# Value products in two parts, and reciprocals of the row sums spread by transfers, in an attention kernel with a depthwise convolution

### What is the reference?

```python
def ref(x, sin, cos, mask, wq, bq, wk, bk, wv, bv, lepe_w, lepe_b, wo, bo):   # x (8, 32, 32, 768), 12 heads of 64
    q = x @ wq.T + bq
    k = (x @ wk.T + bk) * scaling
    v = x @ wv.T + bv
    lepe = conv_depthwise_5x5(v, lepe_w) + lepe_b
    qr = theta_shift(heads(q), sin, cos)      # x * cos + rotate_every_two(x) * sin
    kr = theta_shift(heads(k), sin, cos)
    qk = einsum('bnlm', qr, kr) + mask        # 1024 x 1024 per head
    out = einsum('bnlm,bnmd->bnld', softmax(qk), heads(v))
    return (merge(out) + lepe) @ wo.T + bo

y = x + ref(group_norm(x, 32 groups), ...)
```

### What does the change do?

The value products of a group come in two parts (four of eight key tiles in each), in the second and third slot of the group's round, instead of three parts. The shares of projections per slot are changed. Of VectorE's convolution taps at the end of a step, one moves from slot 16 to slot 17, behind the multiplication there. For groups 0 to 2 of a step VectorE takes the reciprocals, transposes them in 32 x 32 blocks, SyncE writes them to DRAM in four transfers and reads them back in two, broadcast over 64 partitions each, into inv_sb; the multiplication reads inv_sb. The last group keeps the products with the identity and ScalarE's copy. Semaphores and the scratch tensor r_scr come with it.

```diff
...
 
 FREE = 1
 FREE_OEV = 3
+TURN = 32
 
 UNITS = 18
-VALUE_PARTS = ((0, 3), (3, 6), (6, NK))
-SHARE = (9, 9, 9, 9, 9, 9, 6, 6, 6, 9, 5, 4, 4, 6, 0, 0, 4, 4, 0)
-SHARE_LAST = (9, 9, 9, 9, 9, 9, 4, 4, 4, 6, 2, 2, 2, 5, 2, 2, 1, 2, 0)
+VALUE_PARTS = {1: (0, 4), 2: (4, NK)}
+SHARE = (9, 9, 9, 9, 9, 9, 12, 3, 3, 9, 9, 1, 1, 8, 4, 0, 0, 4, 0)
+SHARE_LAST = (9, 9, 9, 9, 9, 9, 7, 3, 2, 6, 4, 1, 1, 5, 3, 1, 1, 2, 0)
 
 
 def group_ends(share):
...
         mask_sb = sb("mask_sb", [P, NMASK, L], fp32)
         neg_max = sb("neg_max", [P, NQ], fp32)
         rowsum = sb("rowsum", [P, NQ], fp32)
-        rowrec = sb("rowrec", [P, NQ], fp32)
+        rowrec = sb("rowrec", [P, NG], fp32)
+        rec_in = sb("rec_in", [P, TURN], fp32)
+        rec_turned = sb("rec_turned", [P, TURN], fp32)
+        inv_sb = sb("inv_sb", [P, GQ], fp32)
         prob = sb("prob", [P, NPROB, L], fp32)
         p_turned = sb("p_turned", [P, 2, 2, NK, GQ], fp32)
 
...
             def residual(b, a):
                 sp.dma_start(x_res[:, a % 2, :], xt[b, :, a // 2, a % 2 * HALF:(a % 2 + 1) * HALF]).then_inc(s_xr[a % 2], 16)
 
+            def inverse_rows(t, g):
+                sp.wait_ge(s_turned, t * (NG - 1) + (g + 1))
+                sp.sem_inc(s_gate, 1)
+                sp.wait_ge(s_att, t * NG + g + FREE)
+                for a in range(P // TURN):
+                    sp.dma_start(r_scr[:, a * TURN:(a + 1) * TURN],
+                                 rec_turned[a * TURN:a * TURN + NG, :]).then_inc(s_rscr, 16)
+
+            def inverse_spread(t, g):
+                sp.wait_ge(s_rscr, (t * (NG - 1) + (g + 1)) * 16 * (P // TURN) + FREE)
+                for h in range(2):
+                    sp.dma_start(inv_sb[h * HD:(h + 1) * HD, :].rearrange("c (u p) -> c u p", p=P),
+                                 r_scr.rearrange("(u h) p -> h u p", h=2)[h].unsqueeze(0).to_broadcast([HD, 2, P])
+                                 ).then_inc(s_spread, 16)
+
             def weights_kq(p, j):
                 sp.wait_ge(s_proj, p * 6 + 4)
                 sp.dma_start(w_sb[:, 0:2], w_scr[j, :, 0:2]).then_inc(s_wkq, 16)
...
 
                     sp.wait_ge(s_min, t * NQ + max(i - NMASK + 1, 0) + FREE)
                     sp.dma_start(mask_sb[:, i % NMASK, :], mask[j * 2 + i % 2, i // 2]).then_inc(s_mask[i % NMASK], 16)
+                    if i in (7, 11, 15):
+                        inverse_rows(t, (i - 7) // 4)
+                    if i in (8, 12):
+                        inverse_spread(t, (i - 8) // 4)
                     if first and i in (4, 5):
                         sp.wait_ge(s_proj, t * 6 + 6)
                         g.load(sp, xt, b + 1, i - 4, 1 - par)
...
                     if i == (11 if last else 10):
                         swap(t + 1, 1)
                         weights_kq(t + 1, j + 2)
+                inverse_spread(t, NG - 2)
                 if last:
+                    sp.sem_inc(s_gate, 1)
                     sp.wait_ge(g.xlo_ok, (b + 2) * NT)
                     residual(b, 0)
                     residual(b, 1)
+                sp.sem_inc(s_gate, 1)
                 sp.wait_ge(s_s, t * NQ + NQ)
                 for h in range(2):
                     stack_k(t + 1, h)
...
                     nc.scalar.activation(p_turned[:, i // NG % 2, i % 2, :, i // 2 % 2 * P:(i // 2 % 2 + 1) * P],
                                          pt[:].rearrange("p a (k q) -> p (a k) q", q=P), ACT.Copy).then_inc(s_ev, 1)
 
-                def inverse_out(g):
-                    act.wait_ge(s_pv, t * NG + (g + 1) + FREE)
-                    if g == 0:
-                        act.wait_ge(s_otlo, t + FREE)
-                    nc.scalar.activation(attended_of(j)[:, g * GQ:(g + 1) * GQ], pv[:, 1, :], ACT.Copy).then_inc(s_inv, 1)
+                def inverse_out():
+                    act.wait_ge(s_pv, t * NG + NG + FREE)
+                    act.wait_ge(s_otlo, t + FREE)
+                    nc.scalar.activation(attended_of(j)[:, (NG - 1) * GQ:NG * GQ], pv[:, 1, :], ACT.Copy).then_inc(s_inv, 1)
 
                 def tap_products(k):
                     r, c = k // KS, k % KS
...
                 ends = group_ends(SHARE_LAST if last else SHARE)
                 own_biases(t + 1, jn)
                 for i in range(NQ + 5):
-                    if i in INVERSE_AT:
-                        inverse_out(INVERSE_AT[i])
+                    if INVERSE_AT.get(i) == NG - 1:
+                        inverse_out()
                     if LAG <= i < NQ + LAG:
                         turned_out(i - LAG)
                     if i < NQ:
...
                             pe.wait_ge(shared.aff_ok, b + 2)
                     for k in range(k_first, k_stop):
                         for h in range(2):
-                            nc.tensor.matmul(pv[h * HD:(h + 1) * HD, 0, :], v_nat[:, k, h, :],
+                            mm = nc.tensor.matmul(pv[h * HD:(h + 1) * HD, 0, :], v_nat[:, k, h, :],
                                              p_turned[:, g % 2, h, k, :], start=(k == 0), stop=(k == NK - 1))
                     if k_stop < NK:
                         return
-                    pe.wait_ge(s_rec, t * NG + (g + 1))
-                    for u in range(2):
-                        for h in range(2):
-                            at = NG * g + 2 * u + h
-                            mm = nc.tensor.matmul(pv[h * HD:(h + 1) * HD, 1, u * P:(u + 1) * P],
-                                                  rowrec[:, at:at + 1].to_broadcast([P, HD]), ident[:],
-                                                  start=True, stop=True)
+                    if g == NG - 1:
+                        pe.wait_ge(s_rec, t + 1)
+                        for u in range(2):
+                            for h in range(2):
+                                at = 2 * u + h
+                                mm = nc.tensor.matmul(pv[h * HD:(h + 1) * HD, 1, u * P:(u + 1) * P],
+                                                      rowrec[:, at:at + 1].to_broadcast([P, HD]), ident[:],
+                                                      start=True, stop=True)
                     mm.then_inc(s_pv, 1)
 
                 share = SHARE_LAST if last else SHARE
...
 
                     if i == NQ + LAG:
                         values(NG - 1, 0, NK)
-                    elif i >= LAG + NG and (i - LAG) % NG < 3:
+                    elif i >= LAG + NG and (i - LAG) % NG in VALUE_PARTS:
                         values((i - LAG - NG) // NG, *VALUE_PARTS[(i - LAG) % NG])
                     project(t + 1, sum(share[:i]), sum(share[:i + 1]), 1 - par if last else par, b + 1 if last else None)
                 if last:
...
 
         @block.vector
         def _(dve):
-            for free in (s_min, s_res, s_pv, s_t, s_ev, s_ota, s_att, s_exp, s_othi, s_otlo, s_add, *s_store):
+            for free in (s_min, s_res, s_pv, s_t, s_ev, s_ota, s_att, s_exp, s_othi, s_otlo, s_add, s_rscr, *s_store):
                 dve.sem_inc(free, FREE)
             dve.sem_inc(s_oev, FREE_OEV)
             nc.vector.memset(v_pad[:], 0.0).then_inc(s_ready, 1)
+            nc.vector.memset(rec_in[:], 1.0).then_inc(s_ready, 1)
             dve.wait_ge(s_const, 16 * (NCONST + 1))
             nc.vector.tensor_scalar(pbias[:, :, 0], cols[:, :, COL_K], HD ** -0.5, None, ALU.mult).then_inc(s_ready, 1)
             nc.vector.tensor_copy(pbias[:, :, 1:3], cols[:, :, COL_Q:COL_V + 1]).then_inc(s_ready, 1)
             nc.vector.tensor_scalar(sin_sb[:], sin_sb[:], sign[:, 0:1], None, ALU.mult).then_inc(s_ready, 1)
-            dve.wait_ge(s_ready, 4)
+            dve.wait_ge(s_ready, 5)
 
             def rotate_cos(p, n):
                 dve.wait_ge(s_swap[n], p * 32 + 32)
...
 
                 def inverse(g):
                     dve.wait_ge(s_exp, t * NQ + NG * (g + 1) + FREE)
-                    nc.vector.reciprocal(rowrec[:, NG * g:NG * g + NG], rowsum[:, NG * g:NG * g + NG]).then_inc(s_rec, 1)
+                    sums = rowsum[:, NG * g:NG * g + NG]
+                    if g == NG - 1:
+                        dve.wait_ge(s_pv, t * NG + FREE)
+                        nc.vector.reciprocal(rowrec[:], sums).then_inc(s_rec, 1)
+                        return
+                    n = t * (NG - 1) + (g + 1)
+                    dve.wait_ge(s_rscr, (t * (NG - 1) + g) * 16 * (P // TURN) + FREE)
+                    nc.vector.reciprocal(rec_in[:, 0:NG], sums).then_inc(s_recin, 1)
+                    dve.wait_ge(s_recin, n)
+                    nc.vector.transpose(rec_turned[:], rec_in[:]).then_inc(s_turned, 1)
 
                 def attended(g):
-                    dve.wait_ge(s_inv, t * NG + (g + 1))
-                    nc.vector.tensor_tensor(attended_of(j)[:, g * GQ:(g + 1) * GQ], pv[:, 0, :],
-                                            attended_of(j)[:, g * GQ:(g + 1) * GQ], ALU.mult).then_inc(s_att, 1)
+                    own = attended_of(j)[:, g * GQ:(g + 1) * GQ]
+                    if g == NG - 1:
```

(29 more changed lines are left out.)

### What does the profiler show before the change?

The page is one execution under the profiler, slowest core; times in us unless marked ns, Lnnn a source line. Parts: engine busy times, 40 slices in busy tenths (PEclk is TensorE's granted clock), DMA queues, the critical chain, the costliest instruction groups (busy, mean ns, idle before and its releaser), DMA issues.

```text
span 4005.2 us, 74026 instructions
## 1 busy us (share of the span) xinstructions
PE 3837.4 (96%) x24560; PEld 2230.3 (56%) x24560; DVE 3121.1 (78%) x3300; ACT 2950.1 (74%) x3943; POOL 2320.7 (58%) x868
## 2 busy tenths in 40 slices
PE   3999999999999999999999999999999999999999
PEld 1555555555555555555545555556555565555555
DVE  4798858989489894988849888588965889669885
ACT  3787858878487884878748887578866887678884
POOL 1566636667266672657726576366754666456663
PEclk9999999999999999999999999999999999999999
DMA  7655545555555455555555554555545555465554
GB/s 279 208 170 164 169 151 205 172 169 167 167 185 171 163 175 175 173 178 168 160 183 163 179 167 144 202 178 175 162 144 197 174 173 158 148 213 172 170 164 134
DMA packets 222360, 698.10 MB, mean 174 GB/s; under 512 B 30400, under 2 KB 30656, under 8 KB 217792
## 3 DMA queue, kind: packets, MB, share of 16 engines
q1 hardware_dynamic: 208192, 668.67, 51.3%
q10 hardware_dynamic: 13824, 25.17, 1.6%
HBM read 530.67 MB, written 34.60 MB: 141 GB/s over the span
## 4 chain that ended last, share of the span: by engine, by line
PE 76%; issue 9%; DVE 6%; ACT 4%; DMA 1%; SPq 1%; POOL 0%; DVEq 0%; ACTq 0%; POOLq 0%
PE pj L719 24%; PE pv L778 15%; PE ps L758 14%; PE pt L766 13%; PE ps L823 8%; DVE dw L903 3%; DVE ps L937 2%; PE pv L786 2%; ACT prob L653 1%; ACT p_turned L618 1%; PE ps L731 1%; ACT tap L634 1%; PE pv L169 1%; DMA out_t<-out_sb 1%; ACT kq L583 0%
## 5 line engine op out<-in xcount | busy, mean ns | idle before, releaser
L563 POOL TENSOR_TENSOR dw_all<-dw_all,tap 128x1024 f32<-128x1024 f32 x576 | 1588.6, 2758 | 692.7 <-ACT tap L634 675.4
L719 PE MATMUL pj<-x,w_sb 128*128 128x512 f16 x5292 | 1281.7, 381 | 54.7 <-DMA w_sb<-w_scr 40.7
L937 DVE CUSTOM_DVE_ANT_0 ps<-ps,mask_sb 128x1024 f32<-128x1024 f32 x768 | 940.6, 1225 | 414.0 <-PE ps L758 268.7
L903 DVE SCALAR_TENSOR_TENSOR dw<-v_pad,dw_cols,dw 128x1024 f32<-128x1024 f32 x480 | 1060.1, 2208 | 3.1
L653 ACT ACTIVATE prob<-ps,neg_max 128x1024 f32<-128x1024 f32 x768 | 856.5, 1115 | 212.0 <-DVE neg_max L937 204.6
L618 ACT ACTIVATE p_turned<-pt 128x1024 f32<-128x1024 f32 x768 | 786.9, 1025 | 218.8 <-PE pt L766 216.4
L778 PE MATMUL pv<-p_turned,v_nat 128*64 128x256 f32 x6144 | 783.8, 393 | 64.1 <-DVE o_split L914 50.2
L719 PEld LDWEIGHTS pj<-x,w_sb 128*128 128x128 f16 x5292 | 487.1, 98 | 636.9 <-issue 150.8
L766 PEld LDWEIGHTS pt<-ident,prob 128*128 128x128 f32 x6144 | 712.7, 141 | 174.3 <-issue 52.6
L766 PE MATMUL pt<-ident,prob 128*128 128x128 f32 x6144 | 801.3, 273 | 6.2 <-ACT p_turned L618 5.9
L634 ACT ACTIVATE tap<-v_pad,dw_cols 128x1024 f32<-128x1024 f32 x672 | 788.4, 1173 | 2.0 <-POOL dw_all L563 2.0
(11 more groups left out here) (79 smaller groups left out, 2630.8 us busy)
## 6 DMA issues: line engine op xcount, KB each, us to landing
mask_sb<-mask_in SPq DMA_DIRECT2D x768, 512.0 KB, 3.5
kq_swap<-kq SPq DMA_DIRECT2D x196, 256.0 KB, 2.4
w_sb<-w_scr SPq DMA_DIRECT2D x50, 768.0 KB, 4.5
x<-xt_in SPq DMA_DIRECT2D x18, 1536.0 KB, 9.7
k_hihi<-kq_swap SPq DMA_DIRECT2D x196, 128.0 KB, 2.3
k_lolo<-kq_swap SPq DMA_DIRECT2D x196, 128.0 KB, 2.4
q_stack<-kq_swap SPq DMA_DIRECT2D x196, 128.0 KB, 2.3
x_res<-xt_in SPq DMA_DIRECT2D x96, 256.0 KB, 2.9
```

The lines of the kernel that those rows point to most:

```text
L563: nc.gpsimd.tensor_tensor(dw_all[:], tap[:, 0] if k == 1 else dw_all[:], dw[:] if k == DW_AT else tap[:, n % 2], ALU.add).then_inc(s_add, 1)
L719: mm = nc.tensor.matmul(pj[:], w_sb[:, n, k, s, :], g.xn[buf][:, k, m, h * HALF:(h + 1) * HALF], start=(y == 0), stop=(y == PER - 1))
L903: ins = nc.vector.scalar_tensor_tensor(image, src, dw_cols[:, w:w + 1], image, ALU.mult, ALU.add)
L937: nc.vector.tensor_tensor_reduce(out=ps[:, i % 2].rearrange("p a n -> p (a n)"), in0=ps[:, i % 2].rearrange("p a n -> p (a n)"), in1=mask_ ...
```

### What were the times without the change?

| What | Before |
|---|---|
| time, median of 3 runs | 4006.2 us (4005.69 to 4007.36) |
| the profiled execution's own time | 4007.02 us |
| its span | 4005.2 us |
| granted TensorE clock | 0.994 |
| busy: TensorE matmul, weight load | 3837.4 us (96%), 2230.3 us (56%) |
| busy: VectorE, ScalarE, GpSimd | 3121.1 us (78%), 2950.1 us (74%), 2320.7 us (58%) |
| chain that ended last | PE 76%, issue 9%, DVE 6%, ACT 4%, DMA 1% |
| longest waits of TensorE after the start | 50.2 us in 18 waits, value products for VectorE's multiplication |

### What happened to the run time?

The kernel now needs 0.64% more time.

The changed kernel takes 4032.8 us (median of 4 runs, 4031.7 to 4034.1) against 4006.8 us before: a ratio of 1.0064, 95% interval 1.0046 to 1.0081. It is slower by 26 us.

What follows compares the result with a forecast made beforehand. TensorE, busy for 96% of the span, was taken as the bound, with VectorE setting the pace at step ends. 2 x 0.9 us less 0.4 us gave 1.4 us a step, 67 us in all: 3939 us, range 3895 to 3980.

Steps and rivals of the forecast that it cites:

- Three of four products with the identity off TensorE: Products with the reciprocals, in three of four groups, leave TensorE: 87.5 us of the 116.6 us that all four cost.
- The price of a block: One group's products with the reciprocals hold TensorE for 0.75 us, less 0.2 us for a longer gap behind the third part.
- A group also loses one boundary: Two parts of value products instead of three save 0.17 us ahead of a part and about 0.2 us behind it.
- 2 x 0.9 us, take off 0.4 us: First two groups save 0.9 us each; VectorE's transposes and semaphores in full slots 9 and 13 cost 0.4 us.
- 1.4 us a step, 67 us in all: Net saving of a step, from its first two groups with nothing counted for the last group; 67 us in all.
- the third group's saving: At the end of a step, expected to be largely lost, as the last eviction of the probabilities ends almost as late.
- ScalarE loses three evictions a step, which lie off the path: ScalarE has three evictions fewer in each step; they were said to lie off the path.
- With one tap ahead of that multiplication this wait goes: At the end of a step, the last value products' wait of 0.82 us for VectorE was to go.
- The strongest way to a slower kernel: Six more transfer issues a group delay the last stack: 3 us stall a step, 4083 us; slower by over 0.2%: 0.10.

### Why was the prediction wrong?

**What the change was forecast to do, and the main cause of the outcome.** A gain of 67 us (3939 us, range 3895 to 3980) was forecast; the change costs 26 us. It does take 70 us of busy time off TensorE, but TensorE's idle time grows from 168 to 265 us. The main cause is the new arrangement of value products and projections, two parts together with the new shares: the same kernel with transfers and moved tap, but parts and shares as before, takes 3983.4 us, 49 us less. Taking the transfers out instead gives back 22 us (4010.4 us), and putting back the shares alone or the tap alone makes the kernel 17 or 16 us slower still. The 49 us are what the arrangement costs with transfers and moved tap in place; without the transfers, parts, shares and tap together cost 4 us (4010.4 against 4006.2 us). An image takes six steps: a first, two middle ones, a norm and a split step, which also prepare the next image, and a last. The 49 us lie in the norm steps (2.8 us in each of 8), the middle steps (1.1 us in each of 16) and the first steps (1.2 us in each of 8). Two mechanisms show in the traces.

The first is that TensorE reaches the projections before ScalarE has emptied their buffer. With three parts, the first slot of a group had 1.5 us of value products between the transposes and the projections, and most of the wait for ScalarE's eviction passed behind them. With two parts they are gone from that slot, and its 12 projections wait. A norm step's slot 6 in the changed kernel (timeline), where ScalarE is late as it also loads tables, twice 1.28 us, for the next image's norm:

```profile
1323.58 1.28 ACT L187 ACT_TABLE_LOAD   x1
...
1326.07 1.28 ACT L683 ACT_TABLE_LOAD   x1
...
1326.24 1.04 PE L796 MATMUL pt<-ident,prob 128*128 128x128 f32 x8
...
1328.48 0.68 ACT L614 ACTIVATE kq<-pj,biases 128x512 f32<-128x512 f32 x1
...
1329.21 2.76 PE L749 MATMUL pj<-x,w_sb 128*128 128x512 f16 x12 [1.93 <-ACT kq L614]
```

and in the kernel with transfers and moved tap alone:

```profile
1312.33 1.52 PE L808 MATMUL pv<-p_turned,v_nat 128*64 128x256 f32 x12
...
1312.77 0.68 ACT L614 ACTIVATE kq<-pj,biases 128x512 f32<-128x512 f32 x1
...
1313.78 1.47 PE L749 MATMUL pj<-x,w_sb 128*128 128x512 f16 x6
```

Over the kernel the waits for ScalarE's copy of kq are 70.5 us against 19.5 us, and those of the transposes for ScalarE's eviction of the probabilities 42.2 us against 17.7 us: 75 us more together. In slots 6 and 10, which lost their value products, the waits for the copy of kq are 39 us in the changed kernel and 17 to 30 us in the five other kernels with two parts; in the five with three parts there are none. In the middle steps slot 6 has no such wait: there the copy of kq is waited for in slot 2, behind the second mechanism.

The second is the order in which VectorE and GpSimd get their turn. A tap of VectorE takes 1.28 us when GpSimd is idle and up to 3.4 us when it begins just after an addition of GpSimd. In the middle steps of the changed kernel the third multiplication comes 7.6 us after the start of slot 15, against 5.8 us with parts and shares as before; it now waits for the later products (0.86 us in the step shown). Both taps behind it then fall on GpSimd's additions: 6.66 us for two, against 4.58 us with parts and shares as before. So VectorE is late for the next step, whose slots 0 to 2 take 10.63 us against 9.47 us. Being late alone doesn't do it: without the transfers the multiplication comes 8.0 us after the start of slot 15, but the two taps take only 2.30 and 1.28 us, and slots 0 to 2 take 9.55 us.

**"Three of four products with the identity off TensorE", 87.5 us.** The work went as said (busy time of that group from 116.6 to 29.3 us), and was on the path where TensorE sets the pace: slot 8 and slot 12 of a middle step shrank from 4.59 to 4.15 us and from 4.16 to 3.72 us with the transfers alone. The price of a block was 0.44 us there, not 0.55 us (0.75 less 0.2).

**"A group also loses one boundary", 0.4 us.** In slots 6 to 12 of the middle steps the kernel with two parts and new shares is 0.95 us faster than the one with parts and shares as before, for two groups, of which 0.43 us are two projections fewer at 0.21 us each (12 take 2.76 us and 6 take 1.47 us above): 0.26 us a group. And the end of the step gives back nearly all of that: 20.58 us against 19.71 us, of which 0.43 us are two projections more.

**"2 x 0.9 us, take off 0.4 us", 1.4 us for the first two groups.** Slots 6 to 12 of the middle steps gained 1.8 us, and 1.4 us without the two projections that left them. The number was met partly by luck: block and boundary together brought 0.7 us a group and not 0.9, and the 0.4 us taken off for VectorE's transposes and semaphores happened to make up for it; no run shows them as a loss of their own.

**"1.4 us a step, 67 us in all".** This is the step that failed, and it failed twice. It counted nothing against the gain of the first two groups at the borders of a step: the tap put behind the multiplication and the evictions that the value products had hidden were priced at nothing, and the start of the next middle step lost 1.1 us (slots 0 to 2, from 9.48 to 10.63 us; 9.34 us with the tap put back, 9.47 us with parts and shares put back), so that a middle step gained 0.4 us and not 1.4 us. And it took one middle step for all 48: the first, norm, split and last steps lost 1.2, 0.8, 0.7 and 1.4 us each. That makes 7 us won in 16 steps and 33 us lost in 32, where 67 us were to be won.

The transfers show the second error by themselves. With the transfers alone the middle steps gained 1.66 us, even more than 1.4, because the third group's saving wasn't lost there (20.32 to 19.71 us). But in the norm and split steps, two of six, where VectorE and GpSimd also work for the next image, the kernel with the transfers alone is 3.1 and 3.4 us slower. It takes 4026.2 us, 21 us more than the kernel before, for a part of the change that was to bring most of the gain.

**"ScalarE loses three evictions a step, which lie off the path".** An engine off the path still sets when the others start. In the norm steps with the transfers alone GpSimd waited 0.61 us for ScalarE's tap where it had waited 1.47 us, began 0.5 us ahead of VectorE's last tap instead of 0.35 us behind it, and that tap took 3.25 us instead of 1.28 us. That ScalarE's missing copy of 0.38 us is what turned the order around is argued from the traces, not isolated by a run. That the turn, and not VectorE's load, sets the delay is shown: a tap cut to 32 elements still took 2.2 us there, and with the last two taps cut the kernel with the transfers alone remained 23 us above the kernel before with the same cut (4000.9 against 3977.8 us).

The Trainium skill, SBUF — State Buffer, section "SBUF: two separate sides", says that a VectorE operation with two inputs in SBUF and a GpSimd operation that reads SBUF take the shared pair of ports as an exclusive lock, for the whole instruction, whoever starts first. The trace agrees: 1.28 us for the tap and 3.14 us for the addition when VectorE is first, 3.25 us and 2.67 us when GpSimd is.

**The clock.** The prediction left it out. TensorE idled 6.1 us at the end of the norm steps with the transfers alone, and its 32 products then took 5.68 us instead of the 3.67 us that they take at the upper level of 2.4 GHz. The mean granted clock of that kernel was 0.984 or 0.985 in all four executions, which is about 121 us at 1.2 GHz; less than half of that is lost, since TensorE stands idle for part of it. In the changed kernel the clock is no part of the 26 us: it was 0.993 to 0.996 in four executions, and the kernel before had 0.990 to 0.997. The Trainium skill, TensorE: Matmul & The Clock Gate, section "HAM oscillation — how this bites in real kernels", tells of a matmul kernel whose waits for transfers between groups of matmuls bring the clock down again; the traces here agree, with waits for VectorE in their place (0.70 over the 11.5 us around the wait of 6.1 us).

**"With one tap ahead of that multiplication this wait goes".** It fell from 50 to 38 us. With the transfers in and parts and shares as before, moving the tap was worth 43 us (4026.2 to 3983.4 us), which the prediction had counted as nothing; 58 us of waits for the multiplication went (110 to 52 us). With all the rest changed it was worth 16 us (4049.3 to 4032.8 us), and with transfers and two parts but the old shares it cost 13 us (4036.7 to 4049.9 us).

**The strongest way to a slower kernel** was named as the transfer queue pushing the stacks behind the next scores. The kernel did get slower, but not that way: the stacks were waited for once, 5.8 us, as before, and the spread reciprocals never. VectorE's waits for masks, on the same queue, grew from 92 to 143 us (91 us with the rest of the change and no transfers); no run isolates what that costs TensorE. The effects of the four parts don't add up, so no share of the 26 us belongs to one of them alone: the transfers cost 21 us alone and 22 us on top of the other three, yet with the moved tap they are in a kernel that is 23 us faster. The moved tap on the kernel before, without transfers, was not run.

### What carries over to other kernels?

Here 70 us of work were taken off an engine that was 96% busy, and its idle time grew by 97 us, as the other engines' order of work was touched as well. Before a saving is multiplied by the number of steps, look at the end of each kind of step, not at one. Work that stands between a buffer's last write and its next use hides the eviction between them; before moving it away, look at what it hides. And when VectorE reads two tensors from SBUF while GpSimd works, ask who begins first at each place on the path, because here half a microsecond decided over two. And test the parts of a change together, not only one by one: the moved tap was worth 43 us, 16 us or minus 13 us, by what stood around it.

### What did the runs show of the hardware?

- A VectorE tap of 1024 elements a partition took 1.28 us alone and 3.4 us when begun just after an addition of GpSimd of 2.36 us; one of 32 elements took 0.23 us alone and 2.22 us in that place. The wait stands inside the instruction's duration, so VectorE looks busy for 11.46 us of the 11.50 us shown below, where much of it is waiting.
- An idle stretch of TensorE of 6.1 us was followed by products at half clock, 5.68 us for 32 instead of 3.67 us, and the granted clock of the whole kernel shows it: 0.985 against 0.994 in the profiled executions. In a norm step of the changed kernel a wait of 2.35 us was followed by the lower level too: the clock was 0.50 from 1374 to 1377 us, and the 32 products took 5.36 us.
- The reciprocals, written to DRAM in four transfers of 0.5 KB and read back in two of 64 KB, each spread over 64 partitions, landed in 2.8 us (median of the read) and were never waited for.

Windows of the kernel with the transfers alone, at the end of a norm step (us; busy us of PE, PEld, DVE, ACT, POOL with instructions; granted clock; DMA share; GB/s):

```profile
1365.50:1377.00 11.50, 5.50 (x32) 3.26 (x34) 11.46 (x7) 3.60 (x5) 8.13 (x4) 0.70 0.51 148
```
